# Attention's weighted values in four column strips instead of one head at a time

## The diff under test

Four heads are gathered. For each, v's 9 columns are the stationary operand and the exponentials stream; head j writes PSUM partitions 32j to 32j+8 of one bank. ScalarE copies the 128x256 result out, TensorE transposes it back in two 128x128 steps, and VectorE divides for these four heads. The ring of evacuated exponentials grows from 2 to 6, the ring of inputs shrinks from 6 to 5. All five order strings are new: TensorE's has 2002 spare steps for 1843 and 1019 steps of lane b for 1147; VectorE's has 1508 steps of lane b for 1412, ScalarE's 1284 for 1220.

```diff
-XR = 6
+XR = 5
+PT = 6
...
+        oS = sb("weighted_v_copy", [128, 256])
...
-        pT = sb("pT", [128, 2, 384])
-        rsum = sb("rsum", [128, 2 * HEADS])
+        pT = sb("pT", [128, PT, 384])
+        rsum = sb("rsum", [128, 8])
...
+            def y_end(q):
+                b, h0 = 4 * q // HEADS, 4 * q % HEADS
+                dve.wait_ge(M.oT.sem, L.at(M.oT, q + 1))
+                o = S.bank[2][:, 256:512].rearrange("p (t h e) -> p t h e", t=2, h=4)
+                rs = rsum[:, :].rearrange("p (t h) -> p t h", t=2)
+                nc.vector.reciprocal(rs, o[:, :, :, DH]).then_inc(L.sem, L.one())
                 yield
                 dve.wait_ge(L.sem, L.n)
...
+                for t in range(2):
+                    y = yat[:, 2 * b + t, h0 * DH:(h0 + 4) * DH].rearrange("p (h d) -> p h d", d=DH)
+                    ins = nc.vector.tensor_tensor(y, o[:, t, :, 0:DH], rs[:, t, :].unsqueeze(2).to_broadcast([128, 4, DH]), ALU.mult)
...
-                if r == HEADS + 3:
-                    yield from y_end(0)
-            yield from y_end(1)
+                if r >= 9 and (r - 9) % 4 == 0:
+                    yield from y_end((r - 9) // 4)
...
-                if 3 <= r < NH + 3:
-                    m = r - 3
...
-                    nc.tensor.matmul(o0, pT[:, m % 2, 256:384], vx[:, 2 * b, h, :], start=True, stop=True)
-                    nc.tensor.matmul(o1, pT[:, m % 2, 0:128], vx[:, 2 * b, h, :], start=True, stop=False)
-                    nc.tensor.matmul(o1, pT[:, m % 2, 128:256], vx[:, 2 * b + 1, h, :], start=False, stop=True).then_inc(M.o.sem, 1)
...
+                if r >= 6 and (r - 6) % 4 == 0:
+                    q = (r - 6) // 4
+                    b = 4 * q // HEADS
+                    pe.wait_ge(M.pE.sem, L.at(M.pE, 4 * q + 4))
+                    if q:
+                        pe.wait_ge(M.y.sem, L.at(M.y, q))
+                    for last in range(2):
+                        for j in range(4):
+                            h = 4 * q % HEADS + j
+                            blocks = pT[:, (4 * q + j) % PT, :].rearrange("p (i n) -> p i n", i=3)
+                            strip = S.bank[2][32 * j:32 * j + DH + 1, 0:256].rearrange("p (i n) -> p i n", i=2)
+                            if last:
+                                ins = nc.tensor.matmul(strip[:, 0, :], vx[:, 2 * b + 1, h, :], blocks[:, 1, :], start=False, stop=True)
+                            else:
+                                nc.tensor.matmul(strip, vx[:, 2 * b, h, :], blocks[:, 0:3:2, :], start=True, stop=False)
+                    ins.then_inc(M.o.sem, 1)
+                    yield
+                if r >= 7 and (r - 7) % 4 == 0:
+                    q = (r - 7) // 4
+                    pe.wait_ge(M.oE.sem, L.at(M.oE, q + 1))
+                    for t in range(2):
+                        ins = nc.tensor.transpose(S.bank[2][:, 256 + 128 * t:384 + 128 * t], oS[:, 128 * (1 - t):128 * (2 - t)], ident[:, :])
+                    ins.then_inc(M.oT.sem, 1)
+                    yield
...
-                    if m >= 2:
-                        act.wait_ge(M.o.sem, L.at(M.o, m - 1))
-                    nc.scalar.activation(pT[:, m % 2, :], S.bank[1][:, 0:384], ACT.Copy).then_inc(M.pE.sem, 1)
+                    if m >= PT:
+                        act.wait_ge(M.o.sem, L.at(M.o, (m - PT) // 4 + 1))
+                    nc.scalar.activation(pT[:, m % PT, :], S.bank[1][:, 0:384], ACT.Copy).then_inc(M.pE.sem, 1)
+                    yield
+                if r >= 6 and (r - 6) % 4 == 0:
+                    q = (r - 6) // 4
+                    act.wait_ge(M.o.sem, L.at(M.o, q + 1))
+                    if q:
+                        act.wait_ge(M.oT.sem, L.at(M.oT, q))
+                    nc.scalar.activation(oS[:, :], S.bank[2][:, 0:256], ACT.Copy).then_inc(M.oE.sem, 1)
                     yield
```

More of the change, by code:

```diff
@@ L72 @@
-ORDER_DVE = (
[L73 to L91, removed]
@@ L92 @@
-ORDER_ACT = (
[L93 to L103, removed]
-    "aca2b3cab6ab3a2b3a2b3ab5aba2b3a2b3a2b3c4ab3ab3c2b3acb3ab3ca2ba2bc5abac2acab4c5acacacac6ac2ababac4acbac2baca2"
-    "c6ac6ab2ab3ac4a2c5a2cab2ab2c2b4c7ba4c3bca3cacbac2ba3c5b2a2cab3a2caca6c5b2a2b2c2a2cac4acb4c3a2b4c4bcacb3a2cb2"
-    "cb4ac5b3c3acb2c3ab2ab3c4ab3ab3c4b3a2cb3ab3cab3ab3cab3cacb3c2acb3acacb2cabab3a2b3c4acab3c2b3cb9c4b6cb3ca2b3c"
-    "a2b3ca3b3ab3a5b3c4a2cb3acab3cacb2a2ba2bac2bc3a2ca2cbca3c5a2c2acac5b4c2aca2c8a2c4abcabc2abac3ac2ac2bca2c6ac2a"
-    "b3ab2ac5ac8ac2acac2b2c2ab2ac3ab4cac4acacb4c2b7c6b2cbcb2aba3c4a4b2ab2c4b3ab3acb3c3ab3cab3a2b3ca3b3a2b3a2cb3a"
-    "b3acb3ab2cbcab3ca2cb3ab2cbcaca2b3c4acb3cab2cacbab3ab3c5acb3ac2b3ab3acb3cac3ab3c2acb3ab3ab3c4ac2b3ac2b3ac2bc2"
-    "acbcaca2caba2c5ac17b4c4bc2bc8bc8bc8b3c8b2c8b2c3b2c8b4c4b4c4b4c4b3cb3cb3c2b2c2b2c2b3c2b3c5b3cb2c2bcb9c5b3c2b3"
-    "cb3c4b3cb3c2b3cb6c5b3c2b3cb6c4b3cb3cb3cb3cb12c4b3cb3cb3c2b2c2bc10b4c2b4cb6cbc2b3c2b2cbc2b2c4b2c2b3cb3cb12c4"
-    "b3cb3cb3cb3cb12c4b3cb3c2b3cb3c4b3cb3c2b3cb3c4b3cb3c2b3cb6c4b3c2b3c2b3c2bc2bc4bc71")
@@ L113 @@
-ORDER_POOL = (
-    "ab5a2b2a13ba86bab2a18ba12ba15ba2ca2b2aca7ca6ca6ca9ca3ca9ca3ca6bab2a18ba12ba15ba2ca2b2aca6baca3ba3ba3ca3ca6c"
-    "a5ca5ca2ca61bcabca4ca2baca5ca2ca2ba2cbcac2aba16ba12cbacabab2c3a8ca14ca8ca18cbabcbc2bcacaba2ca4cacba2ca13ba10"
-    "ba5ba4baba3ca2ca2caca7ca17ca4ba3ca2ca3baca10bab3ca7ca3baca7ca3ba2ca4ba2cba3ba3cac2a15ca4ca3ba4ca4cba5ca8ca2b"
-    "aca3c2a6ba5ba3bacbcbcabaca2baba3ca4caca4c2a24ca7ca3c3a2baca4c3ba15cba6ca3caba3ca2ba4ba3ca3bacac3a7ca6ca8ca6c"
-    "a4ca12ca5c3ab2c2bc2bc2b2cbc11b3c17")
+    "b2d10bd53bd4b2d7b2d8b2d31bd4b3d43b5dbd61adbda3b2d10b2ad6ab2a2d7ad27ad4bd9b3ad6ad28a2d4ad8ad2ad5ad13a2d9ad14"
@@ new lines @@
+    "a2d10ad2b5a2bad3ad4b4ab4a3d8ad8ad3adad8ad11a2d10a2d4ad8ad3adad8ad3adad8ad3adad8ad3adad12ad14ad9ad23ad5a3d14a"
+    "d6ad4a2d8ad22ad12ad8ad19a2d4ad8ad3adad8ad3adad8ad3adad8ad3a2d8ad3adad8ad3a2d8ad3adad8ad11a2d10a2d4ad8ad3ada"
+    "d8ad3adad8ad3adad8ad3adad12ad14ad9ad47ad5a3d5bd5b2ad5ab2a2d5b2ad24ad19ad2bd4ad9b3d9a2d5ad9ad2ad5ad8ad3adad14"
+    "a2d9ad13a2d11ad14a2d2b5a2d2badad14a2d6ad8ad13a2d21a2d11ad11ad10a2cacbaba2ca2c2abacb2ac2ab2c3ac3ac2bcb3c2ac2"
+    "a3c4b3ab2abca2c2ac4acacac2a2c2ac2a2cac2aca2cac2a2cac2a2cac3a3c3a2cac3a3c4a2c3a3d5ad12a3d12a2d2ad10a2d2ad9a2"
@@ new lines @@
+    "d13ad14ad9ad47ad5a3d5bd5b2ad5ab2a2d5b2ad30ad12bdad6b3ad21a2d7ad14a2d10ad17a2d2b5a2d2badad16a2d4ad8ad4ad4ad14"
+    "a2d11ad11adbd3ab2adad6b2d3a2dc2b2a8bab3a3ca2c2a2c2ab5abc4ac2a3c4abab2a2bcbca2b2acb3ac5bc2bcb2cababcabcb2cbab"
+    "acb5a2cbabacbcba2bcb4a3b2cbacbcba2bcb4a2cb2abacbcba2bcb4a2cb2cbcbababcb5a2bacba2bcbacbcb4a2b2acba2bcbacbcb5"
+    "a3cbacbc2babc2abc2bc3ad3a3bcb2acab2ca2cb2c2a2c3bc2b3c6a2c6b3cb2cbc2ac6ac2ac6a2c2acbc2b2c2b2c2ab2c2ac5a3c2acb"
+    "c4b3c4a5d3ad4caca2b6a3c2aca5caca2caca2c2aca2c2ac3abac2b2cbabc2bcacbcbab2c4bc2bacb2aba2b2c2bcac2abcb2a2b3ac3a"
@@ new lines @@
+    "b3abacbcbca2bcabc2acbaba3b3cbac2acba2bc2acbabacacbaba2cb3a2cbcacba2bc2acbcba2c2baba2cb2a2babadbababa2b5a3b2"
+    "d2ad2bd4b2ab5d2bd3ab2d2bdbd2ab5d18bd4bd3ababa2bd10bad24ad4a2d3cacbababab2c2b2c2ac2ac2ac2ac2bc3b3c2ac6a3c2ac"
+    "b3cb2cbc3a2c2aca3c5a3c8a3c7bcab2c2ab2c2b2c7a2bd4a2d8b3ad2adadc2a13b5cbac2ac3ac2aba2b2cbacbcac2b2a2b3ac2acacb"
+    "ac4bca2cacb2ac2bababcabcbabacbcb4ababacba2bcbacbcb5a2bacba2bcbacbcb5a2bacbacbcbcbcb5aba3b2cbacbcb5a2bacbacba"
+    "bacbcb5a2bacba2bcbacbcb5ac2bacbcabcbc2bc2bc3a4d17ad8caca2bcab2c3b2a2bc4ac2a2c5a2bc2ac6a3c2acbc5a2c2aca2c5a2b"
@@ new lines @@
+    "c2ac6bac2ac6ac2ac9ba3db5aba2d18a2d4ad8ad4ad5ad30a2d2cabcb2a3b2a2cacb2cac7ac4bab3c4ac2a3cb5abc2ac2a2c4ac2bab2"
+    "abac2bc2bc2bcbcb2c2a2c3bc2acbca2b2cabcb2ca2b2cabcbcba2bab2abcba2b2c2babacb2a2bab3cab2cbca2b3abab2cbcb2ca2b2c"
+    "b2a3b3ca2b2ad2bd4b2d3ba2bab2abd2abdabd3bd4ababdb2ab2ab2d4bdbd4b2ab2ab3d9bd4bd4bd4bd5bd3aba3d19ad8caca2bcab2"
+    "c2b2cab2c2ac2ac11a2bcacb2a2bcac3a2cac5a2c3ac2acb4ababacac3ac3ac2a2cac3a2c3ac4abacb2aca2cb2acacab2c2a2caca2d6"
+    "ad12ad7bcb3a2cacac2b5abc5ac2a3c3bcab2cbab2a2bcbcb2ac4bc2bcb2ac2b2acbcbacbcb2cb4aba2cbcba2bcbacbcb3a3b3cba2bc"
@@ new lines @@
+    "bacb3a3b3ca2bcabcbca2b2cbaba2b3acbcbacb2cbcab2a3b3cacbca2b2cbacbcba2bab2abcababcbcbabacb2ab2abc2bc2bacbabc2"
+    "b2d42caca3bcb2c2acb2cacba2bc2ac4bc2b3ca2c2ac6a2c4acbab4a2bac3ac2ac2ac2a2c2ac3a3bc2b2a3b2c2abc2bc2abcb2c3a2c2"
+    "bc2acbc2ab2c3a2b2c2a2b2ad2bd4b2d3ab2a2bab2cba2bcb2a2b3ab3acabcab2cbcabcb5cabcbcbab2cb3ab2ca3b2c2bcbabcb2ac2"
+    "a2bcbcac5b3c2abc4ac2ab2c2bcba3b3cacab2ac2bcbabacbaba3b3cacac2abcabca2bcacacabcac2bc2bcacac2ac4acac2aca3d3ada"
+    "d8ad9c2a6ca2c2ac3ac3ac15bc2b2c2b2c2b2c9bcb3c11b5cbc12bc2b2d4bd2bd8bd2bcbcb2c2bc2bc2b2cbcb2cb2cb2cb5cbcb2cb2c"
@@ new lines @@
+    "b5c2b2c6b2c2b3c4bcb3c2b2c2b2c2b5cbcb2c3b2c2b2cb3cbcb2cb7cbcbcb2c3b2cbc2bcbcbcbc2bc2bcbc2b2d40c2bcb3cbcbcbcbc"
+    "b2c4bc2bc2b2cbcb2cb2cb2cb5cbcb2cb2cb5cbcb2cb2cb5cbcb2cb2cb5cbcb2cb2cb5cbcb2cbcbc2b5cbc2b2cb2cb2cbc2b2c2bc2b"
+    "c2bcbc2bc2bc74")
+ORDER_DVE = (
```

(54 more changed lines are left out.)

22 lines of the change are left out of this document (7 added, 15 removed).

## What the kernel has to compute

```python
q = proj(Wq) / math.sqrt(DH); k = proj(Wk); v = proj(Wv)
scores = jnp.einsum('bhid,bhjd->bhij', q, k) + bias[None]
scores = jnp.where(causal[None, None], scores, -jnp.inf)
attn = jax.nn.softmax(scores, axis=-1)
y = jnp.einsum('bhij,bhjd->bhid', attn, v)
y = y.transpose(0, 2, 1, 3).reshape(B, T, D) @ Wo.T
return x0 + y
```

## Baseline

| | value |
|---|---|
| time, median of 3 runs | 2767.91 us (2762.08 to 2769.0) |
| the profiled execution's own time | 2769.06 us |
| its span in the trace | 2767.3 us |
| busy: TensorE / its weight loads | 2610.0 us (94%) / 1899.4 us (69%) |
| busy: VectorE, ScalarE, GpSimd | 1942.1, 1605.7, 1375.6 us |
| chain that ended last, by engine | PE 73%, DVE 12%, ACT 6%, issue 5%, POOL 4% |
| mean granted TensorE clock | 0.955 of full |

### Profiler output for the unedited kernel

How to read it: one execution, slowest core, us unless ns; L and a number is a source line. 1 busy time by engine, 2 the same in 40 slices (tenths; PEclk the granted TensorE clock), 3 DMA queues, 4 the chain that set the end, 5 groups by cost and what they waited for, 6 DMA issues and landing times.

```text
span 2767.3 us, 41433 instructions
## 1 busy us (share of the span) xinstructions
PE 2610.0 (94%) x14847; PEld 1899.4 (69%) x14847; DVE 1942.1 (70%) x3753; ACT 1605.7 (58%) x3405; POOL 1375.6 (50%) x1227
## 2 busy tenths in 40 slices
...
GB/s 153 67 67 113 54 69 78 61 92 39 86 38 100 46 71 29 85 24 70 61 20 89 39 84 20 66 58 47 81 17 77 35 62 62 1 5 1 1 5 4
DMA packets 88572, 150.58 MB, mean 54 GB/s; under 512 B 10565, under 2 KB 21485, under 8 KB 88110
## 3 DMA queue, kind: packets, MB, share of 16 engines
...
## 4 chain that ended last, share of the span: by engine, by line
PE 73%; DVE 12%; ACT 6%; issue 5%; POOL 4%; DMA 0%; POOLq 0%; SPq 0%; DVEq 0%; ACTq 0%
PE c_bank L913 15%; PE c_bank L921 15%; PE c_bank L1340 8%; PE a_bank L759 6%; PE b_bank L1073 3%; DVE hst L707 3%; PE b_bank L1062 3%; PE a_bank L749 3%; PE b_bank L1086 2%; PE b_bank L1085 2%; PE a_bank L728 2%; DVE a_bank L701 2%; POOL prod_c L830 1%; PE b_bank L581 1%; PE b_bank L1084 1%
## 5 line engine op out<-in xcount | busy, mean ns | idle before, releaser
L830 POOL TENSOR_TENSOR prod_c<-hst,prod_c 128x512 f32<-128x512 f32 x512 | 664.5, 1305 | 426.5 <-DVE hst L707 399.7
L707 DVE TENSOR_TENSOR_SCAN hst<-dA,a_bank 128x512 f32<-128x512 f32 x512 | 620.7, 1212 | 10.4 <-ACT dA L819 2.6
L819 ACT ACTIVATE dA<-delta,a_neg 128x510 f32<-128x510 f32 x512 | 365.3, 719 | 349.2 <-DVE hst L707 344.6
L913 PE MATMUL c_bank<-c_xT,w 128*128 128x512 f32 x1024 | 539.8, 631 | 13.7 <-ACT weighted_y L956 8.3
L921 PEld LDWEIGHTS c_bank<-w,hid 128*128 128x128 f32 x4096 | 494.5, 193 | 68.2 <-issue 31.3
L921 PE MATMUL c_bank<-w,hid 128*128 128x128 f32 x4096 | 517.5, 279 | 0.2
L1340 PEld LDWEIGHTS c_bank<-ident 128*128 128x128 f32 x3686 | 454.6, 194 | 46.5 <-issue 37.1
L1340 PE MATMUL c_bank<-ident 128*128 128x128 f32 x3686 | 463.8, 278 | 0.2 <-ACT weighted_y L956 0.2
L972 POOL TENSOR_TENSOR xs<-xs,weighted_y 128x512 f32<-128x512 f32 x128 | 169.4, 1323 | 556.5 <-ACT weighted_y L956 556.4
L948 ACT ACTIVATE hid<-c_bank,b 128x512 f32<-128x512 f32 x512 | 349.1, 687 | 148.6 <-PE c_bank L913 146.9
L701 DVE TENSOR_TENSOR a_bank<-du,a_bank 128x512 f32<-128x512 f32 x512 | 348.2, 680 | 46.5 <-PE a_bank L749 44.7
...
## 6 DMA issues: line engine op xcount, KB each, us to landing
prod_c<-c_rows SPq DMA_DIRECT2D x512, 256.0 KB, 3.2
...
```

The source lines that it names most:

```text
L707: nc.vector.tensor_tensor_scan(hst[:, s % RS, :], dA[:, s % RA, :], b_bank, 0.0, ALU.mult, ALU.add).then_inc(M.h.sem, 1)
L819: nc.scalar.activation(half_batches(dA[:, s % RA, :], 1), half_batches(delta[:, h, :], 1), ACT.Exp, scale=a_neg[:, l, h, n:n + 1]).then_in ...
L830: nc.gpsimd.tensor_tensor(prod[:, s % RP, :], hst[:, s % RS, :], cring[:, s % RC, :], ALU.mult).then_inc(M.pp.sem, 1)
L913: nc.tensor.matmul(S.bank[up_bank(e, c)][:, :], w1[:, e, c * 128:(c + 1) * 128], S.xT[:, :], start=True, stop=True).then_inc(M.up.sem, 1)
```

## Forecast, written ahead of the run

TensorE was taken to bound the kernel from about 700 us on. Strips gaining 60 us to 3 us, spare steps costing 10 us and a ring worth a few us were summed to about 30 us less: 2738 us, range 2690 to 2810.

## Timing with the edit

Change in run time: -2.3%.

| | before | after |
|---|---|---|
| time, median | 2768.45 us | 2700.66 us (2699.89 to 2702.53) |
| ratio | | 0.9769, 95% interval 0.9754 to 0.9783 |
| profiled execution, its span | 2767.3 us | 2698.1 us |
| TensorE busy / not busy in the span | 2610.0 / 157.3 us | 2506.0 / 192.1 us |
| mean granted TensorE clock | 0.955 | 0.969 |

What follows compares the result with a forecast made beforehand.

Steps and rivals of the forecast that it cites:

- TensorE bounds the kernel from where attention runs: From about 700 us on, TensorE holds 73% of the chain of waits and is busy 90% or more of most stretches.
- The old products: Three products per head on TensorE, removed by the change: 0.56 us a head, 143 us over 256 heads.
- The overlap of the strips: TensorE's streamed products in four strips overlap in pairs, about five of eight steps: 1.6 us for four heads.
- changing the array's shape: Switching TensorE to and from the strips' shape costs about 0.2 us a change, 0.4 us for four heads.
- the prediction's best case: All four strips overlap fully on TensorE: 1.3 us for four heads against 2.24 us, 60 us gained in all.
- The spare steps: 159 more spare steps at 0.22 us each, 35 us if none falls into idle time; 10 us expected to cost.
- The rings: The deeper ring of exponentials loosens waits worth a few us.
- its two overlaps: Strips on TensorE overlap fully (1.3 us for four heads) or by pairs (2.2 us): 60 us to 3 us gained.
- its slower case: Strips do not overlap: 3.2 us for four heads, 61 us more, about 2835 us; slower by over 0.3%: chance 0.28.

## Afterwards

### Why the prediction was wrong

**TensorE bounds the kernel from where attention runs: held.** With all four heads' products put into one column strip, so that they could not overlap, TensorE had 124 us more to do and the kernel became 88 us slower, at the same clock: 71% of the work reached the end.

**The old products cost 0.56 us a head: held in the kernel before, at full clock.** Put back into the changed kernel they took 2.58 us for four heads and not 2.24 us, as only the first of twelve in a row takes 0.12 us and the others 0.22 us. A step with 128x128 weights right behind them also took 0.10 us longer than elsewhere (0.99 us for 0.89 us), which the prediction did not count. They also cost clock, below.

**The overlap of the strips was mis-sized.** The prediction expected the two instructions of an fp32 product to hold up the next strip, so that four heads take about 1.6 us, and 0.4 us more for changing the array's shape. The chain after the change has 0.55 + 0.22 = 0.77 us for four heads, all included: 0.64 us of streaming for one head (three quarters of the 0.86 us of 512 columns) and 0.13 us more. So all four run beside each other, though each fp32 product is two instructions. The 0.4 us for the shape was too much as well. The way in is the 0.13 us (0.10 us with a single strip, 0.53 us for 0.43 us). The way out cost nothing where the score product follows, 0.31 us with the strips or without, and 0.20 us where a product with 128x128 weights follows, 1.09 us for 0.89 us. Scores follow about half of the times that four heads are gathered (30 of 62 in the chain of the kernel with one strip, which has the same order). With the transposes, and without what the step behind pays in either form, that is 0.99 us against 2.24 us, and 64 x 1.25 = 80 us less work, where the prediction's best case was 60 us. When all four heads were put into one strip, they took 2.70 us and the kernel 2788.47 us in place of 2700.66 us. The Trainium skill states in TensorE: Matmul & The Clock Gate, Part 3: Packing small matmuls — row/col tiling, that matmuls in different tiles of the array run concurrently. The trace agrees: eight instructions take 0.55 us where one after another they would take 1.7 us.

**The clock was missing from the sum.** The prediction priced all steps at full clock. In the kernel before the mean granted clock was 0.955, and part of the loss lay in stretches where TensorE was never idle. The windows view of the kernel before shows one:

```profile
1388.00:1396.00 8.00, 8.00 (x48) 5.75 (x48) 2.58 (x16) 7.34 (x20) 2.26 (x5) 1.00 0.02 4
1396.00:1404.00 8.00, 8.00 (x61) 6.98 (x60) 1.93 (x12) 7.64 (x26) 2.51 (x3) 1.00 0.00 0
1404.00:1412.00 8.00, 8.00 (x27) 5.28 (x27) 3.18 (x11) 4.76 (x11) 0.00 (x0) 0.54 0.00 0
1412.00:1420.00 8.00, 8.00 (x20) 4.58 (x20) 3.14 (x11) 2.93 (x7) 0.00 (x0) 0.50 0.01 2
```

TensorE is busy for 8.00 of 8 us throughout; from 1396 to 1404 us four heads follow each other closely with their 9-column products, and then the clock is at 0.54 and 0.50, the 1.2 GHz level. Moving 128 columns in place of 9 shows that the narrow products are the cause of a part of the loss. In the kernel before, it lifted the clock from 0.955 to 0.958 up to 0.969 to 0.971, and the time fell by 11 us in spite of some 16 us more work. In a kernel with the new order and the old products it lifted the clock from 0.945 to 0.969 and the time fell from 2845.65 to 2781.8 us. Streaming the exponentials, which moves 256 and 128 columns, does the same as a side effect: the clock is 0.969 with four strips and with one. The Trainium skill says on the same page, section What's actually happening, that the clock gate is set by how busy TensorE has been recently. The trace agrees only if busy does not mean the busy time of the profile, which stood at 8.00 of 8 us as the clock fell.

**The spare steps: the price was too high.** 10 us were expected for 159 more of them. Taking 159 out of the changed kernel gave 2 us.

**The rings: too high as well.** "A few us" were expected of the deeper ring. In the kernel before it changed nothing (ratio 1.0, 0.9982 to 1.0017).

**The forecast's own sum.** The middle of its two overlaps is 31.5 us; with 10 us taken off for spare steps and a few us added for the rings it is about 25 us, not 30, and its slower case adds up to 2839 us, not 2835. That 2700.66 us still lies in the stated range is luck in part: the best case of the sum, 60 us less, ends at 2708 us.

**The main cause, in numbers.** The kernel is faster because the products of four heads run beside each other in four column strips, 0.77 us of TensorE's time where one strip takes 2.70 us and the old products 2.24 us. A higher granted clock adds to it, and what came along with the strips takes a part back. With the old products back in the otherwise changed kernel it takes 2845.65 us, so the new form of the products is worth 145 us in place. 64 us of that came back by widening the old products, through the clock (0.945 to 0.969): the products themselves then take no less time but 0.10 us more for four heads. The other 81 us, at equal clock, are TensorE's time: 2.68 us for four heads against 0.77 us, 64 x 1.91 = 122 us, of which 66% reached the end.

From the kernel before to the changed one there are three measured steps. Widening the products in the old order brought 11 us: 22 to 27 us by the clock, less 11 to 16 us for some 16 us more work. The new order with these widened products, with its rings, copies, transposes back and divisions for every four heads, cost 27 us (2754.98 to 2781.8 us at nearly the same clock). Putting the strips in place of the widened products brought 81 us. Together that is 65 us of the 68 us measured, which is as near as times from different rounds allow. Of the 27 us, the transposes are 64 x 0.22 = 14 us of TensorE's work. How the rest divides between the order, the copies and the divisions is not shown. TensorE's time not busy grew from 157.3 to 192.1 us, and of the 64 times that four heads are gathered only 24 still stand in the chain of waits, where 62 do with one strip. That fits with work that does not all reach the end.
